# A transformer decoder layer with routed experts: x2 in its own buffer, copied into the routed rows by GpSimd, scatters spread over the steps

## What was changed

x2 gets a buffer of its own. VectorE writes it there, and TensorE and the store to memory read it there. At the end of step 3 GpSimd copies it into both halves of `routed` in one instruction, after the eight scatters of the group before have landed; before, it copied the first half into the second. VectorE's write of x2 now waits for that copy of the group before and for the store of x2, not for scatters. VectorE's place where gates and row numbers are written into `routed` waits for the copy too, as do the scatters. GpSimd now issues the two scatters of one sequence in each of the steps 0 to 3, where it issued those of sequence 0 in step 0 and all others in step 1.

```diff
-        x2 = routed[:, 0, :, 0:D]
+        x2 = sb("x2", [T, GB, D])
 ...
 # GpSimd, in a step k of group g
-                    if k == 1 and places(g):
-                        scatter(1)
                     if c:
                         norm_probs(cnt + 1, k % 2, 0)
+                    if k == 3 and places(g):
+                        scatter(k)
                     if k == 3 and more(g):
                         pool.wait_ge(s["scores_done"], 2 * GB * (g + 1))
                         select(g + 1)
                         self_scale(g + 1)
                     if k == 0 and places(g):
                         pool.wait_ge(s["slots_done"], g - 1)
+                        pool.wait_ge(s["rows_laid"], g - 1)
                         pool.wait_ge(s["xs_filled"], 16 * SLOTS // FILL_ROWS)
                         alone(pool)
                         scatter(0)
-                    if k == 1 and places(g):
-                        scatter(2)
                     if k == 1 and routes(g):
                         pool.wait_ge(s["r2_var"], g)
                         rsqrt(rs2[:], mv2[:, :, 1], lne2[:]).then_inc(s["x2_rstd"], 1)
-                    if k == 1 and places(g):
-                        scatter(3)
+                    if 1 <= k <= 2 and places(g):
+                        scatter(k)
 ...
                     if k == 3 and routes(g):
                         pool.wait_ge(s["x2_done"], g)
+                        if not isinstance(g, int) or g >= 2:
+                            pool.wait_ge(s["scattered"], g * (32 * GB) - 32 * GB)
                         alone(pool)
-                        chain.link(pool.tensor_copy(routed[:, 1, :, 0:D], x2))
+                        pool.tensor_copy(routed[:, :, :, 0:D], x2[:].unsqueeze(1).broadcast_to([T, 2, GB, D])).then_inc(s["rows_laid"], 1)
 ...
 # VectorE, route_slots(g)
                 dve.wait_ge(s["rank_read"], g)
+                dve.wait_ge(s["rows_laid"], g)
 ...
 # VectorE, the write of x2
-                            dve.wait_ge(s["scattered"], g * (32 * GB) - 32 * GB)
+                            dve.wait_ge(s["rows_laid"], g - 1)
                             dve.wait_ge(s["x2_saved"], g * 16 - 16)
```

More of the change, by code:

```diff
@@ L205, in decoder @@
                        sA_kept sV_kept sP_done sPT_kept x1T_kept x2T_kept logits_kept ex_done
-                       out_rstd x1_rstd x1_norm x2_rstd x1_saved x1T_split ctxT_split
+                       out_rstd x1_rstd x1_norm x2_rstd x1_saved x1T_split ctxT_split rows_laid
                        dve_chain pool_chain act_chain waited""".split():
@@ L366, in group @@
                     rows2 = x2_d[at_row:at_row + GB * T] if isinstance(g, int) else x2_d[bass.ds(at_row, GB * T)]
-                    sp.dma_start(rows2.rearrange("(b t) d -> t b d", t=T), x2).then_inc(s["x2_saved"], 16)
+                    sp.dma_start(rows2.rearrange("(b t) d -> t b d", t=T), x2[:]).then_inc(s["x2_saved"], 16)
                 if ahead:
@@ L583, in group @@
                         pool.wait_ge(s["x2_done"], g)
+                        if not isinstance(g, int) or g >= 2:
+                            pool.wait_ge(s["scattered"], g * (32 * GB) - 32 * GB)
                         alone(pool)
-                        chain.link(pool.tensor_copy(routed[:, 1, :, 0:D], x2))
+                        pool.tensor_copy(routed[:, :, :, 0:D], x2[:].unsqueeze(1).broadcast_to([T, 2, GB, D])).then_inc(s["rows_laid"], 1)
             all_groups(pool, group, chain, POOL_LINKS)
             pool.wait_ge(s["slots_done"], NG)
+            pool.wait_ge(s["rows_laid"], NG)
             for b in range(GB):
@@ L1360, in _ @@
             down(X * GPX - 1, 2 * GPX - 1)
-POOL_LINKS = 10
+POOL_LINKS = 9
 DVE_LINKS = 50
```

## The computation

```
x  = layernorm(x + self_attention(x))            # 64 sequences, 128 tokens, 128 wide, causal
x2 = layernorm(x + cross_attention(x, ctx))      # 16 heads of 64, 120 + 1 keys; layer norms inside
# mixture of experts over the 8192 tokens: 8 experts, the best 2 of each token
logits = x2 @ Wg.T
top_v, top_i = top_k(logits, 2);  gates = softmax(top_v)
pos  = running count of the tokens that chose the same expert
keep = pos < cap                                  # cap = 2560 rows an expert
exp_batches[expert, pos] = x2[token]              # a scatter of rows
y   = (gelu(inp) * gate) @ W2                     # inp, gate: the halves of exp_batches @ W1
out = layernorm(x2 + sum of gates * y over the token's two experts)
```

## Baseline

| | before |
|---|---|
| time, median of 3 runs (lowest to highest) | 1331.14 us (1328.32 to 1332.27) |
| the profiled execution: its own time, its span | 1330.9 us, 1329.2 us |
| PE, TensorE's matmuls: busy | 1145.8 us, 86% of the span |
| DVE, VectorE: busy | 904.9 us, 68% |
| POOL, GpSimd: busy | 738.8 us, 56% |
| ACT, ScalarE: busy | 711.5 us, 54% |
| GpSimd's scaling of probabilities (line 532), 128 of them | 231.8 us, 1811 ns each |
| issues of the scatter to the routed rows (line 538), 128 of them | 131.0 us, 1024 ns each |

### Profiler output for the unedited kernel

One profiled execution on the slowest core, in us unless ns is written; L12 is line 12 of the kernel. 1 busy time (PEld: TensorE's weight loads), 2 busy tenths in 40 slices (PEclk: granted clock), 3 DMA queues, 4 the chain that ended last, 5 costly groups with the idle time before them and its releaser, 6 DMA issues. The chain is left out here.

```text
span 1329.2 us, 28337 instructions
## 1 busy us (share of the span) xinstructions
PE 1145.8 (86%) x9795; PEld 975.8 (73%) x9795; DVE 904.9 (68%) x2016; ACT 711.5 (54%) x1124; POOL 738.8 (56%) x846
## 2 busy tenths in 40 slices
PE   5899989999999999999999999999972499999800
PEld 4788878787878878787878778787862388888700
DVE  3568777878777787878786777878773254554456
ACT  3666756566665656565666656565641133332225
POOL 4244474745555464747455464647453277777766
PEclk7999999999999999999999999999996699999955
DMA  6551310100001010101000010100000123232378
GB/s 229 208 214 46 134 42 10 41 16 29 22 23 32 13 37 8 40 11 39 18 28 24 21 32 13 40 6 24 6 20 24 56 83 107 85 101 84 107 231 246
DMA packets 70763, 84.78 MB, mean 64 GB/s; under 512 B 8922, under 2 KB 52963, under 8 KB 70720
## 3 DMA queue, kind: packets, MB, share of 16 engines
q1 hardware_dynamic: 61504, 67.28, 15.9%
q0 software_dynamic: 9216, 16.94, 3.9%
HBM read 39.84 MB, written 46.43 MB: 65 GB/s over the span
## 5 line engine op out<-in xcount | busy, mean ns | idle before, releaser
L532 POOL TENSOR_TENSOR P<-P,rec 128x968 f32<-128x968 f32 x128 | 231.8, 1811 | 223.1 <-DVE rec L887 222.7
L875 DVE TENSOR_REDUCE top<-ps_scores 128x8 f32<-128x968 f32 x128 | 147.8, 1155 | 89.5 <-PE ps_scores L1165 84.4
L678 ACT ACTIVATE P<-shifted,rn 128x968 f32<-128x968 f32 x128 | 140.8, 1100 | 110.6 <-DVE shifted L878 110.5
L601 POOL DMA_INDIRECT result_rows<-kT,qT x160 | 156.7, 979 | 71.9 <-issue 68.6
L538 POOL DMA_INDIRECT routed_rows<-routed,slot x128 | 131.0, 1024 | 104.0 <-DVE slot L928 67.9
L1079 PE MATMUL ps_turned<-ident,P 128*121 128x128 f32 x1024 | 143.8, 283 | 35.6 <-POOL P L532 35.5
L885 DVE TENSOR_REDUCE total<-P 128x8 f32<-128x968 f32 x128 | 148.0, 1156 | 29.1 <-ACT P L678 25.6
L1079 PEld LDWEIGHTS ps_turned<-ident,P 128*121 128x121 f32 x1024 | 121.6, 183 | 59.4 <-POOL P L532 46.9
L878 DVE TENSOR_TENSOR shifted<-ps_scores,top 128x968 f32<-128x968 f32 x128 | 149.3, 1166 | 5.5
L1179 PE MATMUL ps_values<-PT,V 121*64 121x128 f32 x2048 | 143.4, 280 | 4.1 <-ACT PT L632 3.9
L632 ACT ACTIVATE PT<-ps_turned 121x1024 f32<-121x1024 f32 x128 | 130.3, 1018 | 30.4 <-PE ps_turned L1079 27.3
(11 more groups left out here) (196 smaller groups left out, 2348.4 us busy)
## 6 DMA issues: line engine op xcount, KB each, us to landing
routed_rows<-unused SPq DMA_DIRECT2D x20, 520.0 KB, 6.1
qT<-routed_rows SPq DMA_DIRECT2D x40, 260.0 KB, 2.7
result_rows<-zeros SPq DMA_DIRECT2D x16, 512.0 KB, 5.8
qT<-result_rows SPq DMA_DIRECT2D x16, 512.0 KB, 5.6
xT<-in_xT_dram SPq DMA_DIRECT2D x16, 256.0 KB
x_raw<-in_x_dram SPq DMA_DIRECT2D x16, 256.0 KB, 2.8
tokens_x<-routed SPq DMA_DIRECT2D x16, 256.0 KB, 2.3
P<-tokens_x SPq DMA_DIRECT2D x16, 256.0 KB, 4.3
```

The costliest lines, as they stand in the source:

```text
L532: pool.tensor_tensor(part, part, rec[half][:].unsqueeze(2).broadcast_to([T, HH, KEYS]), ALU.mult).then_inc(s["probs_normed"], 1)
L601: pool.indirect_dma_start(out=ys_d, out_offset=bass.IndirectOffsetOnAxis(ap=xg[u % RING][:, r, D:D + 1].bitcast(I32), axis=0), in_=yg[u % ...
L678: nc.scalar.activation(P[k % 2][:, HH * half:HH * (half + 1), :].rearrange("p h j -> p (h j)"), shifted[half][:].rearrange("p b h j -> p ( ...
L875: chain.link(v.tensor_reduce(top[:], scores, AX_X, ALU.max))
```

## Expected

TensorE was taken to set the pace, waiting mainly for GpSimd's scaled probabilities. Gains of 30 us in 14 stages and 5 us in the last routed stage, less 2 us reserve, took 1331 to 1298 us, range 1288 to 1315.

## On the chip

Change in run time: -3.4%.

The kernel with the change takes 1285.12 us (median of 4 runs, 1284.24 to 1291.19), beside 1331.70 us before (now the median of four runs, one more than in the table above): a ratio of 0.9664, with a 95% interval from 0.9629 to 0.9699. The profiled execution took 1285.93 us, with a span of 1284.2 us.

What follows compares the result with a forecast made beforehand.

Steps and rivals of the forecast that it cites:

- TensorE sets the pace: Where the change acts, TensorE waits for little but GpSimd's scaled probabilities: 34.1 us over 44 waits, some 2.4 us a stage.
- two causes: In each stage, scatters delay GpSimd's scalings, one by 3 us, and VectorE's x2 write waits for the last to land.
- The sum, 2.1 us in each of 14 stages: Gain from removing TensorE's waits in the stages: about 2.1 us in each of 14, 30 us in all.
- The 2 us kept back for new collisions: Reserve of 2 us taken off the expected gain, for new collisions the change might cause.
- the estimate of 1.2: In step 3, GpSimd's laying of twice the size was to grow from 0.61 us to about 1.2.
- only the pair of step 0 would still stand ahead of a scaling: In steps 0 to 3, two scatters follow each step's scalings, except step 0's pair, which stays in front as before.
- The end of the first part: Last routed stage: x2 about 8 us sooner, slots some 5 to 7 us sooner as they await the laying; 5 taken.
- The forecast's way to a slower kernel: Step 3's laying takes some 6 us, overrunning 4.67 idle; 0.6 us net in 14 stages gives 1340 us; slower 0.06.

## Afterwards

### Why the prediction named the right side and too small a gain

The forecast was 1298 us, 33 us less than before, with a range down to 1288; measured were 1285.1 us. The main cause of the gain is that the two scatters of a group's last sequence no longer stand ahead of GpSimd's first scaling of probabilities in step 2. With x2's own buffer alone, and all scatters in their old places, the kernel took 1320.9 us; with the buffer and only that pair moved one step later 1293.8 us; with the whole change 1285.1 us. With the buffer in place, moving the pair is worth 27.1 us; of the 46.6 us in all, the buffer by itself makes 10.8 and the other moves 8.7. The buffer is what permits the move: while x2 was one of the two copies, all scatters had to be issued before x2 could be written.

**That TensorE sets the pace and waits for GpSimd's scalings of the probabilities** was right: its idle time in a full stage fell from 2.71 to 0.38 us, and the stage from 60.73 to 58.14 us.

**That two causes lie behind its waits, scatters ahead of the scalings and x2's wait for the last landing**, was half wrong. With the landing wait dropped alone, a stage fell only to 60.24 us. In the kernel before, the landing wait and the late scaling ended within half a microsecond of each other:

```profile
546.66 0.98 POOL L538 DMA_INDIRECT routed_rows<-routed,slot  x1 [0.30 <-issue]
547.64 1.84 POOL L532 TENSOR_TENSOR P<-P,rec 128x968 f32<-128x968 f32 x1
...
549.08 1.26 DVE L948 TENSOR_SCALAR routed<-r,mv,rs 128x128 f32<-128x128 f32 x4 [2.58 <-DMA routed_rows<-routed,slot]
```

x2's write began at 549.08 us, when the last pair of scatters had landed, and the scaling that the same pair had held back ended at 549.48. Without the wait, VectorE ran into that scaling: x2's write took 3.39 us instead of 1.10 to 1.26. Where the scaling was made to wait for the write, the write took 1.26 us, with a scatter's issue beside it. So the late scaling was behind this wait too, and the wait for the landing mostly covered it: one pair of scatters made both. The Trainium skill, page SBUF — State Buffer, section Who interferes with whom, says that GpSimd and a VectorE `tensor_scalar` in a two-port mode exclude each other at a port pair that they share, and that the later one waits for the whole instruction. That the held instruction of the write ended 0.09 us behind the scaling agrees with such a wait. By the recorded starts, though, the instruction that was held began 0.71 us before the scaling, and no run here shows the port itself or the mode.

**The sum, 2.1 us in each of 14 stages**, is the step that failed, as a size: 30 us were forecast for the stages, 38.5 were won. The 2.1 us are TensorE's three waits for GpSimd in a full stage; between 150 and 1000 us these waits came to 34.1 us, which the forecast had read, and its sum took less. The sum also left out the wait for VectorE's subtraction behind them (0.27 us a stage), and the busy time itself, which fell from 58.02 to 57.76 us a stage with the same matmuls; that this comes from refilling the engine behind each wait was not tested. Most full stages won 2.6 us. The first won 4.0; x2 had waited 3.83 us for landings there, beside about 2.6 in the others. The last stage that still scores won 3.7 us, since there the waits for GpSimd were longer (5.9 us in all, 1.3 us left).

**The 2 us kept back for new collisions** were not needed. GpSimd's copy of x2 into the routed rows, the laying, grew from 0.61 to 1.04 us, near the estimate of 1.2, and with the two scatters it fitted into GpSimd's idle time in step 3, as forecast. That only the pair of step 0 would still stand ahead of a scaling did not come about: the pair of step 1 still does, but its issue ends at 876.47 us, 0.1 us behind the reciprocal that this scaling needs, and TensorE does not wait there.

**The end of the first part**, forecast at 5 us, brought 5.0 us, by the forecast's own mechanism but with smaller terms. Counted from the token counts of the next to last group, the last x2 was written 6.3 us sooner (after 18.6 us, before 24.9), where about 8 was forecast; from there to the first expert rows it took 1.3 us longer (27.4 us, before 26.1), where 1 to 3 was forecast, since the row numbers now wait for the laying:

```profile
985.13 0.17 DVE L919 TENSOR_SCALAR gate<-ex 128x4 f32<-128x4 f32 x1 [1.35 <-POOL routed L586]
```

The expert part, which the forecast left alone, was 1.5 us shorter in the profiled execution, which is within the spread of the runs. So the forecast missed 12 us of 45: 8.5 in the stages, 2 in the reserve and 1.5 behind them.

**The forecast's way to a slower kernel**, a laying that overruns GpSimd's idle time in step 3, did not occur: of 4.67 us of that time 2.26 are left.

### What to carry to other kernels

Before crediting a wait with the time that it lasts, look at what else ends close to its end: here another instruction on another engine would have blocked the same write nearly as long. Work that an in-order engine issues for memory belongs behind the operations that the pacing engine waits for, and a buffer that permits that order can be worth more than the wait that it removes. When the waits of the pacing engine are summed, count all that stand in one stage, whoever releases them, and compare busy times as well.

### What the runs showed of the hardware

GpSimd's 1.8 us multiplication of 128 x 968 values holds up some VectorE instructions beside it until it ends. Four `tensor_scalar` of 128 x 128 took 3.39 us instead of 1.10, and one `scalar_tensor_tensor` 1.90 us instead of 0.31; the held instructions ended 0.09 and 0.15 us behind the multiplication. A `tensor_reduce` of 128 x 968 beside it kept its time: 1.15 us at 851.55 us, during the multiplication of 851.12, in the kernel where the scaling was held until x2 was written. In the same kernel the issue of an indirect scatter on GpSimd, 0.98 us, lengthened x2's write from 1.10 us to between 1.25 and 1.28; in the last routed stage a write beside an issue took 1.25 us with the whole change, and 1.11 to 1.12 in the five other kernels with the buffer.
